# Second attention: the split of the rotated rows and the filling of the stacks two exponent groups earlier in the turn

## What was changed

Both numbers are positions in a turn of the second attention (`whole` is true there). The four split steps stood at exponent groups 9 to 12 and the twelve transfers at 12; they stand at 7 to 10 and at 10. In the list, the transfers now come ahead of the turning of the first half of the coming maxima, which stays at group 10. The first attention keeps its positions.

```diff
@@ -925,8 +925,8 @@
             for c in range(4):
-                add(x and g == min((9 if whole else 4) + c, NG - 1), "split", i + 2, c)
-            add(x and g == (12 if whole else NG - 1), "stack", i + 2)
+                add(x and g == min((7 if whole else 4) + c, NG - 1), "split", i + 2, c)
+            add(x and g == (10 if whole else NG - 1), "stack", i + 2)
             if g == (10 if whole else NG - 1):
                 add(m, "turn", i + 1, 0, reader="act")
```

## What the kernel has to compute

```python
x = x + _L0_attn_a_ref(_layernorm(x), ...)
x = x + _L0_ffn_ref(_layernorm(x), ...)
x = x + _L0_attn_b_ref(_layernorm(x), ...)     # 16 heads of 8, 512 positions
x = x + _L0_ffn_ref(_layernorm(x), ...)

# _L0_attn_b_ref
qkv = (x @ Wqkv.T).reshape(b, n, 3, H, dh)
q_rot = _rotate(q, cos, sin)
k_rot = _rotate(k, cos, sin)
scores = jnp.einsum('bhqd,bhkd->bhqk', q_rot, k_rot) / jnp.float32(math.sqrt(dh))
scores = scores + decay_bias[None]
scores = jnp.where(causal[None, None], scores, jnp.float32(-jnp.inf))
attn = jax.nn.softmax(scores, axis=-1)
out = jnp.einsum('bhqk,bhkd->bhqd', attn, v)
return out @ Wo.T
```

## Where the time went without the edit

| | |
|---|---|
| time, median of 3 | 2129.63 us (2124.3 to 2130.61) |
| profiled execution | 2137.47 us, span 2135.7 us |
| PE busy | 1477.5 us (69%) |
| DVE busy | 971.1 us (45%) |
| POOL busy | 880.1 us (41%) |
| ACT busy | 671.6 us (31%) |

### Profiler output for the unedited kernel

One profiled execution on the slowest core, in us unless ns is written; L12 is line 12 of the kernel. 1 busy time (PEld: TensorE's weight loads), 2 busy tenths in 40 slices (PEclk: granted clock), 3 DMA queues, 4 the chain that ended last, 5 costly groups with the idle time before them and its releaser, 6 DMA issues. The chain is left out here.

```text
span 2135.7 us, 31221 instructions
## 1 busy us (share of the span) xinstructions
PE 1477.5 (69%) x12328; PEld 874.1 (41%) x12328; DVE 971.1 (45%) x1850; ACT 671.6 (31%) x882; POOL 880.1 (41%) x836
## 2 busy tenths in 40 slices
PE   1477678668766612687888888788886866877772
PEld 0345555345434301343444444344444544544441
DVE  1443364422121233776766777667636525221220
ACT  0133132112111110355555555545562221211110
POOL 2000146348888852211212211112102673588887
PEclk7577589789888856799999999989995988988886
DMA  5211345224434432122111112211104532344343
GB/s 117 56 32 42 87 121 144 60 53 70 61 55 61 43 43 52 36 55 62 41 41 42 47 41 54 59 45 36 42 7 131 144 95 70 54 62 61 55 59 32
DMA packets 181863, 132.00 MB, mean 62 GB/s; under 512 B 16849, under 2 KB 173281, under 8 KB 181730
## 3 DMA queue, kind: packets, MB, share of 16 engines
q1 hardware_dynamic: 136674, 96.54, 16.8%
q0 software_dynamic: 45056, 33.59, 11.8%
HBM read 55.86 MB, written 41.94 MB: 46 GB/s over the span
## 5 line engine op out<-in xcount | busy, mean ns | idle before, releaser
L1541 DVE TENSOR_REDUCE b_mx<-b_ps 128x2 f32<-128x768 f32 (+3 forms) x352 | 390.7, 1123 | 195.1 <-PE b_ps L1331 192.2
L1238 ACT ACTIVATE b_pT<-b_ps 128x1024 f32<-128x1024 f32 x320 | 322.9, 1022 | 240.5 <-PE b_ps L1350 238.6
L617 PE MATMUL f_ps<-f_xgT,f_wexp 128*128 128x512 f32 x512 | 284.2, 706 | 156.2 <-DVE f_hT L782 128.9
L336 POOL DMA_INDIRECT f_xg<-xn,f_tokens x256 | 245.6, 959 | 141.8 <-issue 75.6
L617 PEld LDWEIGHTS f_ps<-f_xgT,f_wexp 128*128 128x128 f32 x512 | 110.7, 228 | 285.3 <-DVE f_hT L782 136.2
L365 POOL DMA_INDIRECT out<-f_eo,f_tokens x128 | 200.1, 1563 | 52.8 <-issue 37.8
L1323 PE MATMUL b_ps<-b_kT,b_qT 62*128 62x128 bf16 (+3 forms) x1024 | 136.5, 317 | 122.7 <-DMA b_kT<-b_parts 79.5
L365 POOL DMA_INDIRECT x<-f_eo,f_tokens x128 | 199.2, 1557 | 53.6 <-issue 37.5
L456 ACT ACTIVATE f_gel<-f_ps 128x512 f32<-128x512 f32 x128 | 76.5, 598 | 434.1 <-PE f_ps L617 410.3
L1296 PE MATMUL b_ps<-b_pT,b_v 128*32 128x512 f32 (+3 forms) x2048 | 201.6, 475 | 1.6 <-ACT b_pT L1238 1.5
L1115 POOL TENSOR_TENSOR b_rstd<-b_ve,b_expo 128x4 f32<-128x4 f32 x16 | 16.8, 1048 | 417.2 <-DVE b_ve L1517 417.2
(11 more groups left out here) (235 smaller groups left out, 2083.8 us busy)
## 6 DMA issues: line engine op xcount, KB each, us to landing
f_wexp<-w_exp SPq DMA_DIRECT2D x32, 384.0 KB, 3.1
b_qT<-b_parts SPq DMA_DIRECT2D x96, 128.0 KB, 2.5
b_kT<-b_parts SPq DMA_DIRECT2D x96, 128.0 KB, 2.5
f_xr<-x SPq DMA_DIRECT2D x32, 256.0 KB
xn<-f_xn SPq DMA_DIRECT2D x32, 256.0 KB
f_xn_again<-xn SPq DMA_DIRECT2D x32, 256.0 KB
x<-f_y SPq DMA_DIRECT2D x16, 256.0 KB
f_xg<-xn,f_tokens POOLq DMA_INDIRECT x256
```

The lines of the kernel that those rows point to most:

```text
L336: nc.gpsimd.indirect_dma_start(xg[:, e, k, :], None, written, indices(e, k))\
L617: last = nc.tensor.matmul(ps[:, 2 + 2 * (u % 2) + half_w, :], wexp[:, s, half_w * FE + j * P:half_w * FE + (j + 1) * P], xgT[:, s, a * 512 ...
L1238: last = nc.scalar.activation(pT[:, g % RING, :], here, ACT.Exp, scale=SCALE)
L1541: last = nc.vector.tensor_reduce(mx[:, t * H + h0:t * H + h0 + heads].rearrange("p (x a) -> p a x", a=2), here.rearrange("p (a x k) -> p a ...
```

## A guess before measuring

TensorE was taken to set the pace of the second attention except at each change of turn; 15 x 2.2 = 33 us less some 2 us of waiting on VectorE gave 2129.6 - 31 = 2099 us, range 2085 to 2114.

## On the chip

New time over old: 1.0052, so slower.

The changed kernel took 2139.36 us (median of 27 runs, 2131.74 to 2148.27), the kernel before 2129.63 us (median of 27, 2117.48 to 2136.22). The ratio is 1.0052, with a 95% interval of 1.0038 to 1.0065. The prediction was 2099 us. The profiled execution has a span of 2136.8 us, that of the kernel before 2135.7 us. These two spans do not show the difference: the stages ahead of the second attention, which the change does not touch, ended 11.8 us later in the profiled execution of the kernel before (its first statistics start at 779.52 us, against 767.75 us). From there to the end it took about 1356 us, and the changed kernel about 1369 us.

The account below looks back on a forecast made before the run.

Parts of the forecast that it names:

- That TensorE's wait of 3.1 us per turn can be won: Second attention, change of turn: TensorE's first row-maximum group waits 3.1 us on average for the twelve stack transfers, outside the start-up.
- That the stacks land 2.2 us earlier, so that 0.9 us of wait is left and the turn is 2.2 us shorter: Change of turn: the split passes two reductions (1.9 us; 2.8 us if TensorE paced), taken as 2.2 us per turn, 15 turns.
- Some 2 us in all for TensorE waiting on VectorE: Second attention: VectorE's split now falls among 1.22 us reductions, taking some 2 us in all off the 33 us gain.
- That the two transfers of the maxima, now behind the stacks, land ahead of need: Coming turn's maxima: transfers some 10 us later, expected a little ahead of their user after the next turn's first maximum groups.
- The strongest way to the other side: Late maxima transfers and crowded VectorE holding TensorE in groups 7 to 10: 2.6 us per turn, about 2137 us; slower 0.03.

## Looking back

### Why the prediction was wrong

**The main cause.** The wait that the change was to remove did go: TensorE's wait for the stacks fell from 34.6 us to nothing over twelve turns. But the four split steps, moved to groups 7 to 10, fall among VectorE's 1.22 us reductions while TensorE has little work of its own, and the turning of the maxima (four transposes on TensorE) asks for one more slot of PSUM in the same groups. TensorE's waits for VectorE rose from 36.5 to 55.0 us, and, more than that, behind this thin stretch its clock fell to 1.2 GHz in every turn. The time at half clock (1.2 GHz) rose from 51 to 122 us in twelve turns, and the busy time of the same 5,764 matmuls from 464.7 to 494.1 us. The balance of -34.6, +18.5 and +29.4 us is 13.3 us, against 11.6 us by which the twelve turns grew, and is the slowdown of 0.5%.

That the clock is a cause by itself is shown twice. The changed kernel with the turning moved from group 10 to 12 kept its waits for VectorE (53.9 us), had half clock for 44 us instead of 122 us, and took 2096.33 us, 1.5% less than the kernel before. And in the changed kernel with its transfers held back, turns differ in the clock alone: VectorE's negations of the first and of the second half of the maxima lie 18.1 us apart where the clock stayed up and 19.7 us where it fell for 3.4 us.

**That TensorE's wait of 3.1 us per turn can be won: right.** With the split left at groups 9 to 12 and half of the transfers started as soon as the first part was ready, the wait went and the kernel took 2093.09 us (ratio 0.9765).

**That the stacks land 2.2 us earlier, so that 0.9 us of wait is left and the turn is 2.2 us shorter: near on the stacks, wrong on the turn.** Counted from VectorE's negation of the first half of the maxima, the split ended after 7.6 us instead of 9.3 us, 1.7 us earlier, and the stacks were full after 18.0 us instead of 19.6 us on the mean. TensorE was ready for them after 16.8 us in the kernel before, so about 1.2 us of wait would be left (an estimate, 18.0 - 16.8). None is left because TensorE itself comes 2.8 us later, after 19.6 us. So the wait of 2.9 us per turn was not won: work that came 2.8 us later took its place. The rest of the 11.6 us that twelve turns grew, about 12 us (an estimate, 11.6 + 34.6 - 12 x 2.8), lies between the change of turn and that negation, where the second half-clock spell named below is longer than before. The sum counted what VectorE saves in its own queue, and not that TensorE is held up by VectorE in groups 7 to 10 and slower behind them.

**Some 2 us in all for TensorE waiting on VectorE: the step that failed on waits.** It measured 18.5 us in twelve turns. The prediction read that VectorE works without a pause there, which means that TensorE follows it, and still priced the crowding as small. With the transfers held back so that the wait at the change of turn was 39.2 us, near the 34.6 us of before, the kernel with the moved split was 40 us slower.

**The clock: left out of the sum altogether.** It cost 29.4 us of TensorE's busy time in twelve turns, more than the added waits. Of the 71 us more at half clock, 41 us are the spell of 3.4 us behind the crowded groups, once in each turn. The other 30 us come from a second spell, told below. The Trainium skill, "TensorE: Matmul & The Clock Gate", under "A second HAM failure mode: psum-queue depth-cycling", tells of a kernel in which TensorE idles for short times between groups of matmuls as it cycles through PSUM, so that the clock swings between its two levels and time is lost in between. The traces agree in part: TensorE waits three times in a row for a slot of PSUM that VectorE still reads (0.56, 1.42 and 0.96 us in the turn shown), and in the changed kernel its clock falls behind these waits in each of the twelve turns. With the transfers held back, it did not fall in three of twelve turns in which it had done the same 3.64 us of work in 6.6 us.

**That the two transfers of the maxima, now behind the stacks, land ahead of need: right.** They are issued by 1095.35 us, their first user starts at 1102.53 us, no wait for them appears, and with the split alone moved and the old order kept the kernel took 2140.58 us, the same as with both.

**The strongest way to the other side**, late transfers of the maxima and a crowded VectorE for 2137 us, had the size and half of the reason. It put 2.6 us per turn on both, and TensorE came 2.8 us later: about 1.3 us were crowding and 1.5 us the clock, and the transfers were not late.

Three things stay open. The changed kernel has a second half-clock spell in each turn, 6.8 us long, 7 us after its start, over the float32 sums and projections; the kernel before has one near the change of turn or at that place, of 3.4 us in seven turns and 6.8 us in four of twelve. It is shorter in sum (41 instead of 82 us) in the kernel that turns the maxima at group 12, where the spell behind the crowded groups is all but gone, but the runs do not show why; with the split at groups 8 to 11 it stayed 6.8 us long in four of the six turns without that spell. What decides whether the clock falls behind a thin stretch is not shown either: the busy time before it and the waits do not tell the turns apart. And it wasn't tried whether the gains of the two fastest kernels add up.

### What to carry to other kernels

Before work is moved to an earlier place to end a wait, look at the engine that will do it there: where it is already full and another engine follows it through a short ring of buffers, the moved work comes back as waits, and where TensorE is thinned out it can come back once more as a lower clock on what follows (here 3.4 us at half clock in each turn). A wait that is gone from the profile is not a wait that was won: count from a fixed event of the turn whether the data came earlier or its user later. A wait for transfers is better shortened from its own side, by starting those whose data is ready. Compare TensorE's busy time for the same count of instructions: when that moves, look at the granted clock (here 464.7 to 494.1 us at a mean clock of 0.95 and 0.89).

### What the runs showed that was not expected

- Half-clock time does not follow the sum of the waits: at nearly equal waits for VectorE (55.0 and 53.9 us) it was 122 and 44 us.
- The changed kernel's turns settle on one length: the first of the twelve takes 48.1 us and each of the last seven 47.8 us, with a spell of 6.8 us and one of 3.4 us at the same places. The turns of the kernel before vary from 45.7 to 48.5 us with the spells they meet.
- Twelve transfers of 128 KB issued from two queues instead of one landed no sooner; they took 5.7 and 4.6 us instead of 2.5 us. The Trainium skill, "DMA: Bandwidth & Descriptors", under "Issuing engines are not separate DMA queues", says that transfers from different issuing engines share the same DMA engines and that spreading them saves only issuing time. This run agrees.
